# First mixture of experts: TensorE starts the next batch one chunk early, and its tokens are staged and routed some chunks sooner

## The chip, the cores and the metric

The kernel runs on one core of a Trainium2 chip. The metric is the device time of one execution in microseconds. The core's engines run side by side and wait for each other by semaphores: TensorE (PE in the profile, its weight loads PEld), VectorE (DVE), ScalarE (ACT), GpSimd (POOL) and SyncE (SP), which issues most DMA.

## What is computed

A small language model over 16 batches of 1,024 tokens with 64 features: an embedding with a convolution, then attention and a mixture of experts, twice over. The change lies in the first mixture of experts (its reference is cut to the core):

```python
def _L0_ffn_ref(x, Wr, br, ln_g, ln_b, W1, b1, W2, b2):
    xt = x.reshape(N, D)
    top_p, top_idx = jax.lax.top_k(softmax(xt @ Wr + br), 2)
    weights = top_p / top_p.sum(axis=-1, keepdims=True)
    xn = layernorm(xt)
    xe = xn[None, :, :] * ln_g[:, None, :] + ln_b[:, None, :]
    h = gelu(einsum('end,edh->enh', xe, W1) + b1[:, None, :])
    y = einsum('enh,ehd->end', h, W2) + b2[:, None, :]
    # out: for each token the two chosen experts' y, weighted
    ...
h = h + _L0_ffn_ref(_layernorm(h), ...)
```

There are 8 experts with 256 hidden features. The kernel computes all 8 for every token and weights them, with a weight of zero for those that are not chosen.

## The kernel before

`emit_moe0` (L844) has one program per engine. `turns` (L908) runs each program's `body(b, par)` for the 16 batches: body 0 is written out, bodies 1 to 14 are a loop of seven turns with two bodies each (the buffers alternate with `par`), and body 15 is written out. At the end of a turn each engine sets its semaphores back (`settle`) and branches.

**Chunks.** A batch is worked in `HT` = 16 chunks of 128 hidden features, two for each expert; term(e) belongs to chunks 2e and 2e+1. The text writes L1(c) for `layer1(c)` (L976): eight matmuls that write chunk c's hidden values for all 1,024 tokens into the PSUM tile `hps` number c mod 2, read from the tokens `xs[par]`. ScalarE then writes gelu(c) into `hid` (L1038). L2(c) is `layer2(c)` (L985): matmuls that add chunk c into `yps`; it waits for gelu(c). VectorE weights each finished expert into term(e) (L1212; for expert 0 straight into `acc`), and GpSimd adds term(e) to `acc` (L1087); that addition is called add(e) here.

**Order on TensorE (L1013).** For ht = 0 to 16: L1(ht), if there is one, then perhaps a side job, then L2(ht-1). So L1 runs one chunk ahead of L2 inside a batch, and the batch ends with L2(14), L2(15), followed by the next batch's L1(0), L1(1), L2(0). L2 of an expert's second chunk also waits for `y_read`: with one credit, L2(2e+1) waits until VectorE has read the result of expert e-1. So L2(9) needs term(3) to be done.

**Side jobs.** The table `SIDE` says at which ht TensorE does a side job into the one PSUM tile `side`, which VectorE must have read before the next one: "back" transposes the previous batch's `acc` back to be added to `h`; "tokens" 0 and 1 transpose the next batch's normalised tokens `xn` into `xs`; "router" multiplies the next batch's tokens with the router weights; "weights" transposes the routing weights `wt`. They stand at ht 2, 4, 5, 7 and 12. Each is short: a tokens or back job is four transposes.

**VectorE (L1194)** goes by the same ht: it reads side jobs, and at each even ht it computes a term. At the router's ht, `route_logits` finds the top two logits and their `gap`, the indices (`top_i`), and one-hot `pick` masks. `route_weights` (at ht 10, before that ht's term(4)) needs `e2` = e to the power of the gap, and ends in `wt`. At ht 3 `measure_mean` sums the previous batch.

**GpSimd (L1074)**: `stage(b+1)` normalises the next batch into `xn` at the head of the body (three tensor operations L1058 and a copy L1059). Then it adds the terms; ahead of add(2) it does `centre` (L1067) for the previous batch, ahead of add(3) it computes `e2` (L1063, called the power here) once the gap is there. Every operation of it waits for the one before.

**SyncE** stores the routing weights once they are in `wts`, and spreads them over the partitions with 16 DMAs into `wb`, for the next batch's terms.

Of the kernel before, what the change touches and what calls it, by code (L numbers as in the profile page):

```python
# [42 lines left out]
HT = EXPERTS * HC  # L43
# [98 lines left out]
def batch(tensor, b):  # L142

    return tensor[:, bass.ds(b * TILES, TILES)]
# [693 lines left out]
WS = 64.0  # L838
TE = TILES * EXPERTS

SIDE = {2: ("back", 0), 4: ("tokens", 0), 5: ("tokens", 1), 7: ("router", 0), 12: ("weights", 0)}


def emit_moe0(nc, h_sb, stats, ident, w, spread):  # L844
    mean, var, r1, r2, s2 = (stats[:, i, :] for i in range(5))
    with ExitStack() as ctx:
# [35 lines left out]
        w_ready = s("w_ready")  # L882
        b1_ready = s("b1_ready")
        xn_ready = s("xn_ready")
        side_done = s("side_done")
        side_read = s("side_read", 1)
        xs_ready = s("xs_ready")
# [20 lines left out]
        def turns(eng, body):  # L908

            body(0, 0, prev=False)  # L910
            with eng.Fori(0, (NB - 2) // 2) as r:
                body(r * 2 + 1, 1, settle=False)
                body(r * 2 + 2, 0)
            body(NB - 1, 1, next=False)

        def due(ht, prev, next):

# [3 lines left out]
        @block.sync  # L921
        def _(sp):
            def spread_weights(par):
                sp.wait_ge(wts_ready.sem, wts_ready.take())
                sp.dma_start(spread[par].rearrange("e (t p) -> (e t) p", p=P), wts[par][:, :]).then_inc(wts_stored.sem, 16)
                sp.wait_ge(wts_stored.sem, wts_stored.take(16))
                for e in range(EXPERTS):
                    for half, rows in enumerate((UPPER, LOWER)):
                        src = spread[par, e, half * HALF:(half + 1) * HALF]
                        sp.dma_start(wb[par][rows, e, :], src.partition_broadcast(D)).then_inc(wb_loaded[e // 2].sem, 16)  # L930

            spread_weights(0)

            def body(b, par, prev=True, next=True, settle=True):
                if next:
                    spread_weights(1 - par)
                if settle:
                    for q in (wts_ready, wts_stored):
                        q.settle(sp)
            turns(sp, body)  # L940

        @block.tensor
        def _(pe):
            side_read.open(pe)
            y_read.open(pe)
            w.wait(pe)

            def fill_side(kind, n, par):

                if kind is None:  # L950
                    return
                if kind == "back":
                    pe.wait_ge(acc_ready.sem, acc_ready.take())
                if kind == "tokens" and n == 0:
                    pe.wait_ge(xn_ready.sem, xn_ready.take())
                if kind == "router":
                    pe.wait_ge(xs_ready.sem, xs_ready.take())
                if kind == "weights":
                    pe.wait_ge(wt_ready.sem, wt_ready.take())
                pe.wait_ge(side_read.sem, side_read.take())  # L960
                if kind == "back":
                    for j in range(TILES // 2):
                        last = nc.tensor.transpose(side[:, j * P:(j + 1) * P], acc[:, j * P:(j + 1) * P], ident[:, :])
                elif kind == "tokens":
                    for j in range(TILES // 2):
                        last = nc.tensor.transpose(side[:, j * P:(j + 1) * P], xn[:, n * TILES // 2 + j, :], ident[:, :])
                elif kind == "router":
                    for t in range(TILES):
                        out = side[:, t * EXPERTS:(t + 1) * EXPERTS]
                        nc.tensor.matmul(out, xs[par][:, t * P:(t + 1) * P], wrh[:, :], start=True, stop=False)  # L970
                        last = nc.tensor.matmul(out, xs[par][:, t * P:(t + 1) * P], wrl[:, :], start=False, stop=True)
                else:
                    last = nc.tensor.transpose(side[0:TE, 0:P], wt[:, :], ident[:, :])
                last.then_inc(side_done.sem, 1)

            def layer1(ht, par):  # L976
                for j in range(2):
                    cols = slice(j * HALF, (j + 1) * HALF)
                    for n, w1 in enumerate((w1h, w1l)):
                        for half in (UPPER, LOWER):  # L980
                            last = nc.tensor.matmul(hps[ht % 2][half, cols], w1[:, ht, half], xs[par][:, cols],  # L981
                                                    start=(n == 0), stop=(n == 1), skip_group_check=True)
                last.then_inc(h_done.sem, 1)

            def layer2(ht, par):  # L985
                expert, chunk = divmod(ht, HC)
                if chunk == HC - 1:
                    pe.wait_ge(y_read.sem, y_read.take())
                pe.wait_ge(gelu_done.sem, gelu_done.take())
                for half in range(2):  # L990
                    last = nc.tensor.matmul(yps[expert % 2][half * D:(half + 1) * D, :], w2_sb[:, ht, :],  # L991
                                            hid[ht % 2][:, half * HALF:(half + 1) * HALF], start=(chunk == 0),
                                            stop=(chunk == HC - 1), skip_group_check=True)
                if chunk == HC - 1:
                    last.then_inc(y_done.sem, 1)


            for ht in range(HT):
                expert, chunk = divmod(ht, HC)
                last = nc.tensor.matmul(hps[0][:, ht:ht + 1], w1f[0:D, expert, chunk * P:(chunk + 1) * P],  # L1000
                                        lnb_sb[0:D, expert:expert + 1], start=True, stop=True)
            last.then_inc(folded_v.sem, 1)
            pe.wait_ge(w_ready.sem, w_ready.take())

            def settle_all():
                for q in (xn_ready, w_ready, gelu_done, y_read, xs_ready, side_read, wt_ready, acc_ready):
                    q.settle(pe)

            for kind, n in SIDE.values():
                if kind != "back":  # L1010
                    fill_side(kind, n, 0)

            def body(b, par, prev=True, next=True, settle=True):  # L1013
                for ht in range(HT + 1):
                    if ht < HT:
                        layer1(ht, par)
                    fill_side(*due(ht, prev, next), 1 - par)
                    if ht:
                        layer2(ht - 1, par)
                if settle:  # L1020
                    settle_all()
            turns(pe, body)
            fill_side("back", 0, 0)

        @block.scalar
        def _(act):
# [3 lines left out]
                act.wait_ge(centred_done.sem, centred_done.take())  # L1030
                nc.scalar.activation(centred[:, :, :], centred[:, :, :], ACT.Square).then_inc(squared.sem, 1)

            def body(b, par, prev=True, next=True, settle=True):
                for ht in range(HT):
                    if ht == 8 and prev:
                        square()
# [10 lines left out]
        def _(pool):  # L1047
# [4 lines left out]
                ins.then_inc(pool_done.sem, 1)  # L1052
                pool.wait_ge(pool_done.sem, pool_done.take())

            def stage(b):
                x = xn[:, :, 0:D]
                for src, stat, op in ((batch(h_sb, b), mean, ALU.subtract), (x, r1, ALU.mult), (x, r2, ALU.mult)):
                    step(nc.gpsimd.tensor_tensor(x, src, wide(batch(stat, b), D), op))  # L1058
                nc.gpsimd.tensor_copy(xn[:, :, D:2 * D], x).then_inc(xn_ready.sem, 1)  # L1059

            def exp_gap():
                pool.wait_ge(gap_ready.sem, gap_ready.take())
# [5 lines left out]
                                        ALU.subtract).then_inc(centred_done.sem, 1)  # L1068

            def settle_all():  # L1070
                for q in (gap_ready, term_done, mean_done, pool_done):
                    q.settle(pool)

            stage(0)  # L1074
            exp_gap()

            def body(b, par, prev=True, next=True, settle=True):
                if next:
                    stage(b + 1)
                pool.wait_ge(term_done.sem, term_done.take())  # L1080
                for e in range(1, EXPERTS):
                    if e == 2 and prev:
                        centre(b - 1)
                    if e == 3 and next:
                        exp_gap()
                    pool.wait_ge(term_done.sem, term_done.take())
                    step(nc.gpsimd.tensor_tensor(acc[:, :], acc[:, :], term[e % 2][:, :], ALU.add))  # L1087
                    pool.sem_inc(term_free.sem, 1)
# [7 lines left out]
        def _(dve):  # L1096
# [6 lines left out]
            def read_side(kind, n, par, b):  # L1103
# [4 lines left out]
                if kind == "back":  # L1108
# [2 lines left out]
                    nc.vector.tensor_tensor(h, h, side[:, :].rearrange("p (j g d) -> p g j d", g=2, d=D),  # L1111
                                            ALU.add).then_inc(side_read.sem, 1)
                elif kind == "tokens":
                    x = xs[par][:, n * HALF:(n + 1) * HALF]
                    link(nc.vector.tensor_copy(x, side[:, :]))
                    nc.vector.tensor_tensor(x[D:P], side[D:P, :], x[D:P], ALU.subtract).then_inc(side_read.sem, 1)
# [74 lines left out]
                dve.wait_ge(squared.sem, squared.take())  # L1191
                nc.vector.reduce_sum(batch(var, b), centred[:, :, :], AX.X)

            def body(b, par, prev=True, next=True, settle=True):  # L1194
                for ht in range(1, HT + 1):
                    if ht == 3 and prev:
                        measure_mean(b - 1)
# [1 line left out]
                        measure_variance(b - 1)  # L1199
                    kind, n = due(ht, prev, next)  # L1200
                    read_side(kind, n, 1 - par, b - 1 if kind == "back" else b + 1)
                    if ht == 10 and next:
                        route_weights()
                    if ht % HC == 0:
                        e = ht // HC - 1
# [723 lines left out]
```

## Time and profile before

| what | us |
|---|---|
| median of 3 runs | 3097.99 |
| lowest and highest | 3097.36, 3102.77 |
| profiled execution, its own time | 3103.21 |
| its span in the trace | 3100.3 |

The page gives busy shares of the span: TensorE 90%, VectorE 69%, ScalarE 63%, GpSimd 35%. The first mixture of experts stands between about 1792 and 2338 us of the span. A row of a timeline starts with its start time and its duration in us; a bracket at its end says how long the engine had been idle before it, and what ended that. Consecutive matmuls are merged ("x4") and overlap, so their distance from start to start tells the pace, not their duration.

### The profile page before, as it was taken

The numbers are of one execution on the slowest core, as the hardware profiler recorded it, in microseconds if no ns is written. First come the engines' busy times: TensorE is split into PE (matmuls) and PEld (weight loads), VectorE is DVE, ScalarE is ACT, GpSimd is POOL, SyncE is SP. The second block draws the span as 40 slices with busy tenths as digits, with TensorE's granted clock in tenths as the row PEclk, the third lists the DMA queues.
The fourth block names the chain that finished last, engine by engine and source line by source line (L and its number), as shares of the span: only waits on it lengthen the run. The fifth ranks groups of instructions, "written<-read, shape, count | busy, mean of one in ns | idle before, by whom it ended". The sixth has DMA issues, their size and how long they took to land. (4 is left out here: it accounts for less than half of the span.)

```text
span 3100.3 us, 49133 instructions
## 1 busy us (share of the span) xinstructions
PE 2795.9 (90%) x18838; PEld 1120.9 (36%) x18838; DVE 2134.2 (69%) x3010; ACT 1939.4 (63%) x2843; POOL 1099.3 (35%) x1030
## 2 busy tenths in 40 slices
PE   6885999999999999999999669999997999999475
PEld 4442233333333333333333234444443554454221
DVE  3443988888988888888888855455444455555567
ACT  2233888888888888888889635555553434333153
POOL 5541332232233232233222234444443222222376
PEclk9995999999999999999999879999997999999688
DMA  7650111110111111111111011211210000000011
GB/s 192 178 149 21 42 39 27 37 41 22 39 41 30 30 41 29 32 41 34 27 41 35 7 56 56 78 60 62 76 56 0 1 0 0 0 0 0 7 54 48
DMA packets 81718, 133.74 MB, mean 43 GB/s; under 512 B 27202, under 2 KB 29379, under 8 KB 81667
## 3 DMA queue, kind: packets, MB, share of 16 engines
q1 hardware_dynamic: 69890, 91.09, 10.8%
q0 software_dynamic: 11776, 41.97, 4.7%
q8 instruction: 32, 0.52, 0.1%
q14 instruction: 20, 0.16, 0.0%
HBM read 77.93 MB, written 4.72 MB: 27 GB/s over the span
## 5 line engine op out<-in xcount | busy, mean ns | idle before, releaser
L717 DVE TENSOR_REDUCE nmax<-ring 128x1 f32<-128x1024 f32 x1024 | 1189.3, 1211 | 122.6 <-PE ring L654 121.5
L767 ACT ACTIVATE exps<-ring,nmax 128x1024 f32<-128x1024 f32 x1024 | 1140.3, 1114 | 201.8 <-DVE nmax L717 200.4
L668 PE MATMUL outT<-exps,vz 128*32 128x256 f32 x8192 | 640.6, 391 | 1.6 <-POOL vz L798 1.1
L654 PE MATMUL ring<-k_stack,q_stack 96*128 96x512 f16 x2048 | 619.0, 387 | 21.1 <-DMA k_stack<-split_lo 13.7
L798 POOL TENSOR_TENSOR vz<-v,rz 128x128 f32<-128x128 f32 x257 | 102.5, 399 | 1038.5 <-DVE rz L724 953.6
L1038 ACT ACTIVATE hid<-hps,b 128x1024 f32<-128x1024 f32 x256 | 283.2, 1113 | 219.9 <-PE hps L981 219.8
L668 PEld LDWEIGHTS outT<-exps,vz 128*32 128x32 f32 x8192 | 168.9, 108 | 419.2 <-issue 337.6
L1424 DVE TENSOR_SCALAR a<-sps 128x1024 f32<-128x1024 f32 x128 | 156.1, 1220 | 212.0 <-PE sps L1325 210.4
L1458 ACT ACTIVATE a<-a 128x1024 f32<-128x1024 f32 x128 | 135.3, 1057 | 253.5 <-DVE a L1424 253.5
L654 PEld LDWEIGHTS ring<-k_stack,q_stack 96*128 96x128 f16 x2048 | 120.7, 98 | 457.6 <-ACT exps L767 313.5
L991 PE MATMUL yps<-hid,w 128*64 128x512 f32 x1024 | 268.7, 603 | 13.2 <-ACT hid L1038 13.2
L1336 PE MATMUL ops<-a,v 128*128 128x512 f32 x512 | 243.5, 598 | 10.3 <-ACT a L1458 9.6
L1087 POOL TENSOR_TENSOR acc<-acc,term 128x512 f32<-128x512 f32 x112 | 142.5, 1273 | 246.3 <-DVE term L1212 246.3
L981 PE MATMUL hps<-xs,w1h 128*64 128x512 f16 x1024 | 199.6, 382 | 2.6 <-issue 2.5
L981 PE MATMUL hps<-xs,w1l 128*64 128x512 f16 x1024 | 199.2, 381 | 0.0
L767 ACT ACTIVATION_READ_ACCUMULATOR exps<-ring,nmax 128x1 f32 x1024 | 197.4, 193 | 0.0
L1212 DVE SCALAR_TENSOR_TENSOR term<-yps,b,wb 128x512 f32<-128x512 f32 x112 | 84.0, 750 | 113.9 <-PE yps L991 112.9
L245 POOL DMA_INDIRECT win<-in_table,idx x128 | 121.5, 949 | 87.9 <-PE psT L263 63.6
L682 PE MATMUL ring<-xT,w_qkv 64*128 64x512 f32 x256 | 131.8, 637 | 16.3 <-ACT exps L767 14.8
L1301 POOL TENSOR_TENSOR a_ql<-a_q,a_qh 128x1024 f16<-128x1024 f32 x16 | 42.0, 2628 | 282.2 <-DVE a_qh L1433 282.2
L263 PE MATMUL psT<-ident,win 128*128 128x128 f32 x640 | 92.8, 287 | 53.1 <-DVE winT L366 27.0
L366 DVE COPY winT<-psT 128x640 f32<-128x640 f32 x64 | 52.6, 823 | 127.6 <-PE psT L263 127.6
(233 smaller groups left out, 3555.2 us busy)
## 6 DMA issues: line engine op xcount, KB each, us to landing
wb<-m_spread SPq DMA_DIRECT2D x256, 128.0 KB, 3.0
q_stack<-split_hi SPq DMA_DIRECT2D x256, 64.0 KB, 2.0
k_stack<-split_hi SPq DMA_DIRECT2D x256, 64.0 KB, 2.0
q_stack<-split_lo SPq DMA_DIRECT2D x128, 64.0 KB, 2.0
k_stack<-split_lo SPq DMA_DIRECT2D x128, 64.0 KB, 2.0
out_h<-h SPq DMA_DIRECT2D x16, 256.0 KB
win<-in_table,idx POOLq DMA_INDIRECT x128, 3.9
w1f<-in_m_w SPq DMA_DIRECT2D x2, 512.0 KB
```

Source lines behind the costliest of these rows:

```text
L654: last = nc.tensor.matmul(tile[:, j * HALF:(j + 1) * HALF], q_st[e.group][:, e.head, e.tile * P:(e.tile + 1) * P], k_st[e.group][:, e.head ...
L668: last = nc.tensor.matmul(outT[h * DH:(h + 1) * DH, quarter], vz[:, e.n % EG, h * DH:(h + 1) * DH], e_sb[:, e.n % EG, h, quarter], start=f ...
L682: last = nc.tensor.matmul(tile[:, j * HALF:(j + 1) * HALF], weight[rows, col:col + P], xT[rows, j * HALF:(j + 1) * HALF], start=True, stop ...
L717: nc.vector.tensor_reduce(nmax[:, e.head:e.head + 1], ring[e.slot][:, :], axis=AX.X, op=ALU.max, negate=True).then_inc(max_done.sem, 1)
L767: nc.scalar.activation(e_sb[:, k, e.head, :], tile[:, :], ACT.Exp, bias=nmax[:, e.head:e.head + 1], scale=1.0, accum_out=zsum[:, k, e.head ...
L981: last = nc.tensor.matmul(hps[ht % 2][half, cols], w1[:, ht, half], xs[par][:, cols], start=(n == 0), stop=(n == 1), skip_group_check=True)
L991: last = nc.tensor.matmul(yps[expert % 2][half * D:(half + 1) * D, :], w2_sb[:, ht, :], hid[ht % 2][:, half * HALF:(half + 1) * HALF], sta ...
L1038: nc.scalar.activation(hid[ht % 2][:, :], hps[ht % 2][:, :], ACT.Gelu, bias=b1_sb[:, ht:ht + 1], scale=1.0 / WS).then_inc(gelu_done.sem, 1)
L1087: step(nc.gpsimd.tensor_tensor(acc[:, :], acc[:, :], term[e % 2][:, :], ALU.add))
L1336: last = nc.tensor.matmul(ops_[:, cols], v_sb[par][:, m * P:(m + 1) * P], a_sb[m % 2][:, cols], start=(m == 0), stop=(m == TILES - 1), ski ...
L1424: nc.vector.tensor_scalar(a_sb[m % 2][:, :], sps[m % 2][:, :], 0.0, S1 ** -0.5, ALU.max, ALU.mult).then_inc(relu_done.sem, 1)
L1458: nc.scalar.activation(a_sb[m % 2][:, :], a_sb[m % 2][:, :], ACT.Square).then_inc(a_ready.sem, 1)
```

## The change

The edits, all in `emit_moe0`:

- TensorE issues the next batch's L1(0) as the batch's seventeenth chunk: after L1(15) and L2(14), and before L2(15). The first batch's L1(0) is issued ahead of the bodies.
- The side jobs move: tokens from ht 4 and 5 to 1 and 3, router from 7 to 5, weights from 12 to 10. "back" stays at 2.
- `route_weights` moves from ht 10 (ahead of term(4)) to ht 8 (ahead of term(3)). The place of the power on GpSimd, ahead of add(3) and behind add(2), stays.
- GpSimd stages one batch further ahead: batch b+2 in body b, one of the four operations ahead of each of add(4) to add(7). A new semaphore `xn_free` keeps it from overwriting `xn` before TensorE has read it.
- The loop has six turns in place of seven; bodies 13, 14 and 15 are written out behind it.

```diff
-SIDE = {2: ("back", 0), 4: ("tokens", 0), 5: ("tokens", 1), 7: ("router", 0), 12: ("weights", 0)}
+SIDE = {1: ("tokens", 0), 2: ("back", 0), 3: ("tokens", 1), 5: ("router", 0), 10: ("weights", 0)}
...
         def turns(eng, body):
 
             body(0, 0, prev=False)
-            with eng.Fori(0, (NB - 2) // 2) as r:
+            with eng.Fori(0, (NB - 4) // 2) as r:
                 body(r * 2 + 1, 1, settle=False)
                 body(r * 2 + 2, 0)
-            body(NB - 1, 1, next=False)
+            body(NB - 3, 1, settle=False)
+            body(NB - 2, 0, stage=False)
+            body(NB - 1, 1, next=False, stage=False)
...
-                for ht in range(HT + 1):
+                for ht in range(1, HT + 1):
                     if ht < HT:
                         layer1(ht, par)
+                    elif next:
+                        layer1(0, 1 - par)
                     fill_side(*due(ht, prev, next), 1 - par)
-                    if ht:
-                        layer2(ht - 1, par)
+                    layer2(ht - 1, par)
                 if settle:
                     settle_all()
+            layer1(0, 0)
             turns(pe, body)
...
-            def stage(b):
+            def stage_part(b, n):
                 x = xn[:, :, 0:D]
-                for src, stat, op in ((batch(h_sb, b), mean, ALU.subtract), (x, r1, ALU.mult), (x, r2, ALU.mult)):
+                if n == 0:
+                    pool.wait_ge(xn_free.sem, xn_free.take())
+                if n == 3:
+                    nc.gpsimd.tensor_copy(xn[:, :, D:2 * D], x).then_inc(xn_ready.sem, 1)
+                else:
+                    src, stat, op = ((batch(h_sb, b), mean, ALU.subtract), (x, r1, ALU.mult), (x, r2, ALU.mult))[n]
                     step(nc.gpsimd.tensor_tensor(x, src, wide(batch(stat, b), D), op))
-                nc.gpsimd.tensor_copy(xn[:, :, D:2 * D], x).then_inc(xn_ready.sem, 1)
...
-                if next:
-                    stage(b + 1)
                 pool.wait_ge(term_done.sem, term_done.take())
                 for e in range(1, EXPERTS):
                     if e == 2 and prev:
                         centre(b - 1)
                     if e == 3 and next:
                         exp_gap()
+                    if e >= 4 and stage:
+                        stage_part(b + 2, e - 4)
                     pool.wait_ge(term_done.sem, term_done.take())
                     step(nc.gpsimd.tensor_tensor(acc[:, :], acc[:, :], term[e % 2][:, :], ALU.add))
...
                 elif kind == "tokens":
+                    if n == 1:
+                        dve.sem_inc(xn_free.sem, 1)
...
-                    if ht == 10 and next:
+                    if ht == 8 and next:
                         route_weights()
```

**TensorE, where one batch ends and the next begins, before** (L981 is a piece of L1, L991 of L2; the first row is L1(15)'s first):

```order
L981 MATMUL hps1<-xs1,w1h 64x512 x2
L981 MATMUL hps1<-xs1,w1l 64x512 x2
L981 MATMUL hps1<-xs1,w1h 64x512 x2
L981 MATMUL hps1<-xs1,w1l 64x512 x2
L991 MATMUL yps1<-hid0,w2 64x512 x2
L991 MATMUL yps1<-hid1,w2 64x512 x2
L981 MATMUL hps0<-xs0,w1h 64x512 x2
```

The same place in the changed kernel (L984 and L994 are its L1 and L2):

```order
L984 MATMUL hps1<-xs1,w1l 64x512 x2
L994 MATMUL yps1<-hid0,w2 64x512 x2
L984 MATMUL hps0<-xs0,w1h 64x512 x2
L984 MATMUL hps0<-xs0,w1l 64x512 x2
L984 MATMUL hps0<-xs0,w1h 64x512 x2
L984 MATMUL hps0<-xs0,w1l 64x512 x2
L994 MATMUL yps1<-hid1,w2 64x512 x2
L984 MATMUL hps1<-xs0,w1h 64x512 x2
```

The next batch's L1(0), from `xs0`, moved between L2(14) and L2(15).

**VectorE around the router, before** (the first row is term(1); `term0` in the fifth row is term(2)):

```order
L1212 SCALAR_TENSOR_TENSOR term1<-yps1,b2,wb1 128x512
L1115 CAST xs0<-side 128x512
L1116 TENSOR_TENSOR xs0<-side,xs0 64x512
L1212 SCALAR_TENSOR_TENSOR term0<-yps0,b2,wb1 128x512
L1127 ISA
L1127 TENSOR_TENSOR logits<-side,stats 128x64
L1130 SCALAR_TENSOR_TENSOR logits<-logits,br 128x64
L1133 MAX top<-logits 128x8 x8
L1135 TENSOR_TENSOR gap<-top 128x8
L1137 MAX_INDEX top_i<-top,logits 128x8 x8
```

And in the changed kernel, again from term(1) on:

```order
L1227 SCALAR_TENSOR_TENSOR term1<-yps1,b2,wb1 128x512
L1142 ISA
L1142 TENSOR_TENSOR logits<-side,stats 128x64
L1145 SCALAR_TENSOR_TENSOR logits<-logits,br 128x64
L1148 MAX top<-logits 128x8 x8
L1150 TENSOR_TENSOR gap<-top 128x8
L1152 MAX_INDEX top_i<-top,logits 128x8 x8
L1154 CAST top_f<-top_i 128x16
L1156 TENSOR_TENSOR pick<-iota,top_f 128x64 x2
L1227 SCALAR_TENSOR_TENSOR term0<-yps0,b2,wb1 128x512
L1163 TENSOR_SCALAR den<-e2 128x8
```

The router's work now stands ahead of term(2), and `den`, which opens `route_weights`, directly behind it.

**GpSimd, from add(1) of a body in the loop, before:**

```order
L1087 TENSOR_TENSOR acc<-acc,term1 128x512
L1067 ISA
L1067 TENSOR_TENSOR m0_centred<-h,stats 128x512
L1087 TENSOR_TENSOR acc<-acc,term0 128x512
L1063 TENSOR_TENSOR e2<-euler,gap 128x8
L1087 TENSOR_TENSOR acc<-acc,term1 128x512
L1087 TENSOR_TENSOR acc<-acc,term0 128x512
```

And in the changed kernel:

```order
L1100 TENSOR_TENSOR acc<-acc,term1 128x512
L1076 ISA
L1076 REGISTER_ALU
L1076 TENSOR_TENSOR m0_centred<-h,stats 128x512
L1100 TENSOR_TENSOR acc<-acc,term0 128x512
L1072 TENSOR_TENSOR e2<-euler,gap 128x8
L1100 TENSOR_TENSOR acc<-acc,term1 128x512
L1068 ISA
L1068 REGISTER_ALU
L1068 TENSOR_TENSOR xn<-h,stats 128x8x64
L1100 TENSOR_TENSOR acc<-acc,term0 128x512
```

The power still stands between add(2) and add(3); one staging operation has come between add(3) and add(4).

## Rows read from the trace of the kernel before

**Rows 1.** The page's head: the span of the profiled execution.

```profile
span 3100.3 us, 49133 instructions
```

**Rows 2.** Waits of TensorE, 1818 to 2332 us: total us, times, longest.

```profile
PE yps L991 <- ACT hid L1038: 13.2, 32, 1.1
```

**Rows 3.** Timeline, end of a loop turn's first body: L2(14), gelu(15), L2(15), L1(0), L1(2).

```profile
2008.24 1.03 PE L991 MATMUL yps<-hid,w 128*64 128x512 f32 x4
...
2008.45 1.11 ACT L1038 ACTIVATE hid<-hps,b 128x1024 f32<-128x1024 f32 x1 [0.61 <-PE hps L981]
...
2009.70 1.08 PE L991 MATMUL yps<-hid,w 128*64 128x512 f32 x4 [0.44 <-ACT hid L1038]
...
2010.59 0.41 PE L981 MATMUL hps<-xs,w1h 128*64 128x512 f16 x2
...
2013.76 0.39 PE L981 MATMUL hps<-xs,w1h 128*64 128x512 f16 x2
```

**Rows 4.** Timeline of TensorE, the turn's last body: L2(14), L2(15), L1(0).

```profile
2040.24 1.03 PE L991 MATMUL yps<-hid,w 128*64 128x512 f32 x4
2041.71 1.08 PE L991 MATMUL yps<-hid,w 128*64 128x512 f32 x4 [0.44 <-ACT hid L1038]
2043.18 0.41 PE L981 MATMUL hps<-xs,w1h 128*64 128x512 f16 x2 [0.39 <-issue]
```

**Rows 5.** Timeline, L2(0) of the first batch.

```profile
1820.14 1.08 PE L991 MATMUL yps<-hid,w 128*64 128x512 f32 x4 [1.06 <-ACT hid L1038]
```

**Rows 6.** Timeline of TensorE, one body: first router matmul; L2(11), behind the weights job.

```profile
2025.55 0.18 PE L970 MATMUL side<-wrh,xs 128*128 128x8 f16 x1
...
2035.03 1.08 PE L991 MATMUL yps<-hid,w 128*64 128x512 f32 x4
```

**Rows 7.** Timeline of VectorE in the same body, from the previous batch's mean to term(4).

```profile
2018.26 0.17 DVE L1187 TENSOR_SCALAR stats<-stats  x1
...
2024.86 0.75 DVE L1212 SCALAR_TENSOR_TENSOR term<-yps,b,wb 128x512 f32<-128x512 f32 x1 [1.38 <-PE yps L991]
...
2027.08 0.64 DVE L1133 MAX8 top<-logits 128x8 f32<-128x8 f32 x8
2027.76 0.17 DVE L1135 TENSOR_TENSOR gap<-top 128x8 f32<-128x8 f32 x1
...
2029.27 0.36 DVE L1141 TENSOR_TENSOR pick<-iota,top_f 128x64 f32<-128x64 f32 x2
2029.67 0.75 DVE L1212 SCALAR_TENSOR_TENSOR term<-yps,b,wb 128x512 f32<-128x512 f32 x1
2030.56 1.24 DVE L1148 TENSOR_SCALAR den<-e 128x8 f32<-128x8 f32 x1
2031.83 0.20 DVE L1149 RECIPROCAL tw<-den 128x8 f32<-128x8 f32 x1
...
2032.81 0.74 DVE L1212 SCALAR_TENSOR_TENSOR term<-yps,b,wb 128x512 f32<-128x512 f32 x1
```

**Rows 8.** Timeline of GpSimd in the same body: centre, add(2), the power, add(3).

```profile
2023.61 1.04 POOL L1067 TENSOR_TENSOR m_centred<-h,stats 128x512 f32 x1 [0.37 <-POOL acc L1087]
2025.69 1.28 POOL L1087 TENSOR_TENSOR acc<-acc,term 128x512 f32<-128x512 f32 x1 [1.04 <-DVE term L1212]
2028.01 1.65 POOL L1063 TENSOR_TENSOR e<-euler,gap 128x8 f32<-128x8 f32 x1 [1.04 <-DVE gap L1135]
2030.50 1.26 POOL L1087 TENSOR_TENSOR acc<-acc,term 128x512 f32<-128x512 f32 x1 [0.84 <-DVE term L1212]
```

**Rows 9.** Timeline ahead of the first batch: the power, den, GpSimd's staging, tw.

```profile
1809.46 1.68 POOL L1063 TENSOR_TENSOR e<-euler,gap 128x8 f32<-128x8 f32 x1 [12.79 <-DVE gap L1135]
...
1811.25 0.94 DVE L1148 TENSOR_SCALAR den<-e 128x8 f32<-128x8 f32 x1 [0.17 <-POOL e L1063]
...
1812.24 2.22 POOL L1058 TENSOR_TENSOR xn<-xn,stats 128x512 f32<-128x512 f32 x2
...
1812.46 0.84 DVE L1150 TENSOR_TENSOR tw<-e,tw 128x8 f32<-128x8 f32 x1
```

More of the change, by code:

```diff
@@ L884, in emit_moe0 @@
         xn_ready = s("xn_ready")
+        xn_free = s("xn_free0", 1)
         side_done = s("side_done")
@@ L932, in _, with body @@
             spread_weights(0)
-            def body(b, par, prev=True, next=True, settle=True):
+            def body(b, par, prev=True, next=True, settle=True, stage=True):
                 if next:
@@ L1011, in _, with body @@
                     fill_side(kind, n, 0)
-            def body(b, par, prev=True, next=True, settle=True):
-                for ht in range(HT + 1):
+            def body(b, par, prev=True, next=True, settle=True, stage=True):
+                for ht in range(1, HT + 1):
                     if ht < HT:
                         layer1(ht, par)
+                    elif next:
+                        layer1(0, 1 - par)
                     fill_side(*due(ht, prev, next), 1 - par)
-                    if ht:
-                        layer2(ht - 1, par)
+                    layer2(ht - 1, par)
                 if settle:
                     settle_all()
+            layer1(0, 0)
             turns(pe, body)
@@ L1031, in square, with body @@
                 nc.scalar.activation(centred[:, :, :], centred[:, :, :], ACT.Square).then_inc(squared.sem, 1)
-            def body(b, par, prev=True, next=True, settle=True):
+            def body(b, par, prev=True, next=True, settle=True, stage=True):
                 for ht in range(HT):
@@ L1070, in settle_all, with body @@
             def settle_all():
-                for q in (gap_ready, term_done, mean_done, pool_done):
+                for q in (gap_ready, term_done, mean_done, pool_done, xn_free):
                     q.settle(pool)
-            stage(0)
+            xn_free.open(pool)
+            for n in range(4):
+                stage_part(0, n)
             exp_gap()
-            def body(b, par, prev=True, next=True, settle=True):
-                if next:
-                    stage(b + 1)
+            for n in range(4):
+                stage_part(1, n)
+            def body(b, par, prev=True, next=True, settle=True, stage=True):
                 pool.wait_ge(term_done.sem, term_done.take())
@@ L1192, in measure_variance, with body @@
                 nc.vector.reduce_sum(batch(var, b), centred[:, :, :], AX.X)
-            def body(b, par, prev=True, next=True, settle=True):
+            def body(b, par, prev=True, next=True, settle=True, stage=True):
                 for ht in range(1, HT + 1):
```

## The prediction

> **What bounds the kernel now.** I read four views, in this order. The page sets the scale: a span of 3100.3 us [rows 1], of which the first mixture of experts takes some 540, in 16 batches of about 32 us. The waits of TensorE in that stretch come next: only one waits on another engine, L2 on gelu, 32 times, 13.2 us in total [rows 2]. That is two waits per batch, so TensorE bounds this stretch, and its idle time sits where a batch ends. The timeline of that place shows why [rows 3]: gelu(15) ends at 2008.45 + 1.11 = 2009.56, L2(15) starts 0.14 later, and with nothing issued ahead TensorE had run dry for 0.44. The next L1(0) starts behind it and its gelu is late again for L2(0). Last, the timelines of VectorE and GpSimd around the router [rows 7, 8] show what the moved side jobs depend on. In a body of before, none of it makes TensorE wait.
>
> **What the early L1(0) saves.** The steady pace of a chunk is 1.72 us: gelu runs 1.11 and idles 0.61 [rows 3]. From L2(14) to L1(2) before takes 2013.76 - 2008.24 = 5.52 us [rows 3] for two and a half chunks of work, which at the steady pace are 4.30. L1(0) between L2(14) and L2(15) gives both gelus their usual cover, so each of the 15 boundaries gives back 1.22: 18.3 us.
>
> Seven boundaries are also the end of a turn. There L1(0) starts 43.18 - 41.71 = 1.47 behind L2(15) instead of 0.89 [rows 3, 4]: 0.58 more for setting semaphores back and branching. With the waits gone the early dispatch may hide a part: L1(0) came 1.61 behind gelu(15)'s end, and in the new order that gelu ends 1.32 behind L2(14), so the next L1 could start at 2.93 where its turn comes at 2.58, 0.35 of loss. So six remaining turns keep 0.35 to 0.58 each, 2.1 to 3.5; I take 2.8, the middle, against 7 x 0.58 = 4.1 paid before: 1.3 gained. In the first batch TensorE idled 1.06 ahead of L2(0) [rows 5]; the first tokens job now falls there, worth 0 to 1.06, taken as 0.5. **Gain: 18.3 + 1.3 + 0.5 = 20.1 us** (19 to 21.5).
>
> **What the moved routing costs.** The number and length of the side jobs stay. Staging is hidden: GpSimd idles 0.84 and 1.04 ahead of two additions even in the busy part of the body [rows 8], each piece is about 1.04 (two staging operations took 2.22 [rows 9]), and it runs where GpSimd waits for a term; a term's buffer is needed two experts later, so an addition that is a microsecond late holds nobody. The distance from the router job to the weights job stays five chunks too (5 to 10, before 7 to 12). But one chain between them gets longer. Before, the power stood free: gap ready, power at once, and den only behind term(3) [rows 7, 8]. Now GpSimd may start the power only behind add(2), add(2) needs term(2), and term(2) stands on VectorE behind the whole router work. Then VectorE stands at den waiting for the power, and **term(3) is queued behind that wait**; L2(9) needs term(3) read.
>
> Count from the router's first matmul, R = 2025.55. Undisturbed, the L2 behind the weights job starts at 2035.03 [rows 6], R + 9.48; it was L2(11) and is now L2(9). The new chain:
>
> - The term behind the router work started at 2029.67, R + 4.12 [rows 7]. A hold of 0.49 comes on top (next paragraph): R + 4.61, ending 0.75 later at 5.36.
> - add(2) starts 0.08 behind (30.50 against 29.67 + 0.75) and takes 1.28 [rows 7, 8]: 6.72.
> - GpSimd's next operation follows 0.37 behind an addition and the power takes 1.65 [rows 8]: 8.74.
> - den follows the power by 0.11 (1811.25 against 1809.46 + 1.68) [rows 9]: 8.85. It took 1.24 before, but it ended at 2031.80, just behind add(3)'s end at 2031.76 [rows 7, 8]; GpSimd is now idle there, and a free operation of this kind and shape took 0.17 [rows 7]. With the 0.03 gap to the reciprocal: 9.05.
> - term(3) starts 0.98 behind the reciprocal (2032.81 - 2031.83) and takes 0.74 [rows 7]: 10.77. TensorE starts about 0.14 behind its release, as behind gelu [rows 3]: 10.91.
>
> So L2(9) starts 10.91 - 9.48 = **1.43 us late** in each body, and nothing catches up behind it.
>
> The hold: in the new order term(1) stands where term(2) stood (2024.86, R - 0.69 [rows 7]), so add(1) runs from R + 0.14 as add(2) did, and centre, 0.37 behind it, from R + 1.79 to R + 2.83 [rows 8]. VectorE's gap is due at R + 2.21 [rows 7], inside it. Ahead of the first batch tw, of gap's shape with two inputs from SBUF, took 0.84 while GpSimd staged, against gap's free 0.17, and ended (1813.30) about when the first of the two merged GpSimd operations did (1812.24 + 1.04) [rows 7 to 9]. So gap ends at about 2.83 + 0.04 = 2.87 instead of 2.38. The first batch has no centre: its stall is 0.94. **Loss: 14 x 1.43 + 0.94 = 21.0 us.**
>
> The Trainium skill, page "SBUF — State Buffer", section "Who interferes with whom", states that VectorE instructions with two SBUF inputs share a read port with GpSimd and that whoever comes first holds it for the whole instruction, while one with a single input outside the two-port modes is free. By that rule gap is held and the MAX8 in front of it is not. One row goes against "the whole instruction": two pick operations with two SBUF inputs ran 0.36 in the middle of the power [rows 7, 8], so not every GpSimd operation holds. If centre held as little as the power does, the sum would be that of the first rival below.
>
> **Sum.** -20.1 + 21.0 = +0.9 us. Against the profiled execution's own 3103.2 us that is 3104.1; it ran 5.2 above the median, as a profiled one may, and the difference carries over: 3098.0 + 0.9 = **3098.9 us**. The error of this case is some 0.2 us on each of 15 stalls, 3 us, and 1 us on the gain: 3095 to 3103.
>
> **The rivals.**
>
> First, the gap is not held. For it speaks that pick was not; against it, that centre has the shape of the staging that held tw. Then every stall is 0.94: 15 x 0.94 = 14.1, -20.1 + 14.1 = -6.0, **3092.0 us**, at the edge of what can be told.
>
> Second, on the slower side: centre holds the MAX8 operations too. They run from R + 1.53 in 0.64 [rows 7], so some five of eight (0.40) would still be due when centre starts; gap would end at 2.83 + 0.04 + 0.40 + 0.17 = 3.44, a hold of 1.06 and a stall of 2.00. 14 x 2.00 + 0.94 = 28.9, +8.8, **3106.8 us**. It decides for slower once centre costs the router chain more than about 0.85 a body. No row shows a MAX8 beside such an operation; it has one input, which speaks against.
>
> Third, den's 1.24 is its own and not the addition's doing: 1.07 more for each of 15 bodies, 16 us, **3115 us**. Its end within 0.04 of the addition's speaks against it.
>
> Fourth, the chain doesn't reach TensorE, because the power comes out as free as before or L2(9) has more room than I count: only the gain is left, **3078 us**. The order on both engines speaks against it. That the early L1(0) does not do what it says (gelu still late at the boundary) is the mirror of this and would leave the loss alone, 3119 us; gelu(15) ends 1.32 behind L2(14) where L2(15) is due at 1.72, so I give it little.
>
> **Chances.** Forecast 0.56, no hold 0.15, MAX8 held 0.14, den's own length 0.04, no stall 0.07, no gain 0.04. A measurement of this kernel can tell about 0.2%, 6.2 us. Faster by more than that: no stall, half of the no-hold case, a little of the forecast's tail: 0.17. Slower by more: most of the MAX8 case, the two small ones and a tail: 0.22. Within: 0.61. The range takes in the first two rivals with their 3 us: 3089 to 3110.
>
> **What the profile after would show.** The waits of TensorE on gelu drop from 32 to about two or three. A new wait on VectorE appears once per body, at L2(9) or the weights job just ahead, some 1.4 us, about 0.9 in the first batch. den shows an idle time that the power ends, and a duration near 0.17. gap takes about 0.66 instead of 0.17, MAX8 stays at 0.64 for eight. add(2) is followed by the power within 0.4. A body takes about 32.2 us instead of 32.0 (2008.24 to 2040.24 [rows 3, 4], less 1.22, plus 1.43), and about 0.4 more at a turn. I would be wrong if TensorE had no wait at ht 10, if side jobs at ht 1 to 3 came too close for VectorE, or if VectorE's own end of a turn, now ahead of a tokens job, delayed it.

## The result and the profile after

| | before | after |
|---|---|---|
| median of 22 runs each, us | 3098.23 | 3094.55 |
| profiled execution, its span, us | 3100.3 | 3094.5 |

The ratio after to before is 0.9985, with a 95% interval of 0.9979 to 0.9992: 3.7 us less where 0.9 more was forecast, a small gain clear of the noise. One of the 22 runs before was a slow one of 3292.7 us, and the ratio goes by the fast runs alone. 0.15% is inside the 0.2% that the prediction called "within", but the direction was wrong. The two profiled spans also differ ahead of the changed stage, where versions with the same code reach the first L2(0) up to 7.5 us apart from trace to trace. So they are compared inside it: from the first batch's L2(0) to the last batch's L2(15) it was 509.8 us (1820.14 to 2329.97) and is 506.1 (1816.89 to 2323.00), 3.7 less, as much as the medians differ by.

The waits of TensorE in that stretch (us in total, times, longest), as in [rows 2]:

```profile
PE side L976 <- DVE wt L1169: 8.6, 15, 0.6
PE yps L994 <- DVEq L1230: 5.4, 15, 0.4
...
PE yps L994 <- ACT hid L1043: 0.4, 1, 0.4
```

The waits on gelu went from 32 to 1, and two new ones came, each once in each of 15 bodies: the weights job (L976) waits for `wt`, and the L2 behind it (L994) for `y_read`, which VectorE sets at L1230 behind term(3).

TensorE at the end of a batch inside a turn, changed kernel, as in [rows 3]: L2(14), L2(15), the tokens job at ht 1.

```profile
2004.53 1.03 PE L994 MATMUL yps<-hid,w 128*64 128x512 f32 x4
...
2006.25 1.03 PE L994 MATMUL yps<-hid,w 128*64 128x512 f32 x4
...
2008.07 0.66 PE L969 MATMUL side<-ident,xn 128*128 128x128 f32 x4
```

L2(15) follows L2(14) by 1.72 us, the undisturbed pace of two halves of a chunk; no row has an idle bracket. At the end of a turn, as in [rows 4]:

```profile
2038.16 1.03 PE L994 MATMUL yps<-hid,w 128*64 128x512 f32 x4
2039.35 0.41 PE L984 MATMUL hps<-xs,w1h 128*64 128x512 f16 x2 [0.16 <-issue]
...
2043.02 0.63 PE L966 MATMUL side<-ident,acc 128*128 128x128 f32 x4 [0.16 <-DVE xs L1131]
```

L1(1) follows L2(15) by 1.19 in place of 0.86, so 0.33 of the turn's end still shows. The back job then waits for VectorE, which reads the tokens job late behind its own end of the turn.

TensorE from the router's first matmul over L2(8) and the weights job to L2(9) and L2(10), as in [rows 6]:

```profile
2017.17 0.18 PE L973 MATMUL side<-wrh,xs 128*128 128x8 f16 x1
...
2024.60 1.03 PE L994 MATMUL yps<-hid,w 128*64 128x512 f32 x4
...
2027.12 0.30 PE L976 MATMUL side<-ident,wt 128*64 128x128 f32 x1 [0.63 <-DVE wt L1169]
2027.78 1.08 PE L994 MATMUL yps<-hid,w 128*64 128x512 f32 x4 [0.36 <-DVEq L1230]
...
2029.55 1.03 PE L994 MATMUL yps<-hid,w 128*64 128x512 f32 x4
```

R is now 2017.17, and L2(9) stands at R + 10.61 where the undisturbed time is R + 9.48: 1.13 us late. VectorE and GpSimd in that body show the chain, as in [rows 7] and [rows 8]. VectorE:

```profile
2018.72 0.65 DVE L1148 MAX8 top<-logits 128x8 f32<-128x8 f32 x8
2019.40 0.65 DVE L1150 TENSOR_TENSOR gap<-top 128x8 f32<-128x8 f32 x1
...
2021.78 0.75 DVE L1227 SCALAR_TENSOR_TENSOR term<-yps,b,wb 128x512 f32<-128x512 f32 x1
2025.74 0.17 DVE L1163 TENSOR_SCALAR den<-e 128x8 f32<-128x8 f32 x1 [3.21 <-POOL e L1072]
2025.95 0.20 DVE L1164 RECIPROCAL tw<-den 128x8 f32<-128x8 f32 x1
...
2026.93 0.75 DVE L1227 SCALAR_TENSOR_TENSOR term<-yps,b,wb 128x512 f32<-128x512 f32 x1
```

GpSimd:

```profile
2018.97 1.04 POOL L1076 TENSOR_TENSOR m_centred<-h,stats 128x512 f32 x1 [0.37 <-POOL acc L1100]
2022.61 1.27 POOL L1100 TENSOR_TENSOR acc<-acc,term 128x512 f32<-128x512 f32 x1 [2.60 <-DVE term L1227]
2024.07 1.65 POOL L1072 TENSOR_TENSOR e<-euler,gap 128x8 f32<-128x8 f32 x1 [0.18 <-POOL acc L1100]
2027.75 1.27 POOL L1100 TENSOR_TENSOR acc<-acc,term 128x512 f32<-128x512 f32 x1 [2.04 <-DVE term L1227]
```

These rows are centre, add(2), the power and add(3). In the bodies written out behind the loop, centre's row has a shorter wait:

```profile
2244.09 1.04 POOL L1076 TENSOR_TENSOR m_centred<-h,stats 128x512 f32<-128x512 f32 x1 [0.18 <-POOL acc L1100]
```

In the first body shown, gap takes 0.65 and ends 0.04 behind centre's end (2020.01); MAX8, which ran into the same centre, still takes 0.65 for eight. den sits idle for 3.21 until the power is there and then takes 0.17. Every link stands where the prediction put it, but the power starts 0.18 behind add(2), not 0.37, and den 0.02 behind the power, not 0.11.

### The profile page after: what moved, and what is told of

It reads as the page before. It is cut to its first block and busy times, and to the rows that moved or that the text cites. A ratio compares the mean times of both kernels' runs of the same rounds, so it can differ in the third digit from the quotient of the medians.

```text
span 3094.5 us, 49197 instructions
## 1 busy us (share of the span) xinstructions
PE 2788.6 (90%) x18838; PEld 1123.9 (36%) x18838; DVE 2124.1 (69%) x3010; ACT 1941.2 (63%) x2843; POOL 1099.4 (36%) x1030
## 5 line engine op out<-in xcount | busy, mean ns | idle before, releaser
L994 PE MATMUL yps<-hid,w 128*64 128x512 f32 x1024 | 267.3, 600 | 5.8 <-DVEq L1230 5.4
L984 PE MATMUL hps<-xs,w1h 128*64 128x512 f16 x1024 | 198.8, 382 | 0.9 <-issue 0.8
L984 PE MATMUL hps<-xs,w1l 128*64 128x512 f16 x1024 | 198.7, 381 | 0.0
L809 POOL TENSOR_TENSOR split_lo<-split_in,split_hi 128x1024 f16<-128x1024 f32 x64 | 136.5, 2132 | 5.0
```

The lines of the kernel that those rows point to most:

```text
L809: nc.gpsimd.tensor_tensor(lo[i][:, :], split_in[i][:, :], hi[i][:, :], ALU.subtract).then_inc(split_done.sem, 1)
```

## The experiments

The theory (A): the early L1(0) gains about 20 us, and the stall at L2(9) and the weights job, set by the chain router, held gap, term(2), add(2), power, den, term(3), gives about 16 back. The rivals: the gain is small and the chain costs nothing (B); the chain is there but the wait for the power is not what sets it (C). The ratios below are to the kernel before, from runs on the same chip; "stretch" is that from the first L2(0) to the last L2(15), 509.8 us before and 506.1 after.

**The early L1(0) alone.** The kernel before with one edit, `SIDE`, staging and routing as they were:

```diff
-                for ht in range(HT + 1):
+                for ht in range(1, HT + 1):
                     if ht < HT:
                         layer1(ht, par)
+                    elif next:
+                        layer1(0, 1 - par)
...
+            layer1(0, 0)
             turns(pe, body)
```

> The kernel before with one edit: TensorE issues the next batch's L1(0) between L2(14) and L2(15). Side jobs, staging and routing stay where they were. Theory A (the early L1(0) gains about 20 us and the moved routing chain gives 17 of them back): about 20 us faster than before, near 3078, since xs is ready long before the end of a body and nothing waits at ht 12. Rival B (the early L1(0) itself gains only the 3.7 us seen, the routing chain costs nothing): about 3094. No stall at the weights job; the waits on gelu gone.

Measured: ratio 0.9948 (0.9934 to 0.9962), 16 us less; the stretch is 493.0 us, 16.9 less. B is out: one edit brings four times what the whole change brings. Compared with the 20 expected, some 3 us are missing, and the timeline of TensorE and GpSimd at a turn's end has them: L2(1), the tokens job and the staging ahead of it.

```profile
2039.16 1.03 PE L991 MATMUL yps<-hid,w 128*64 128x512 f32 x4
...
2041.27 0.66 PE L966 MATMUL side<-ident,xn 128*128 128x128 f32 x4 [0.22 <-POOL xn L1061]
```

```profile
2037.04 1.04 POOL L1060 TENSOR_TENSOR xn<-h,stats 128x512 f32 x1 [0.99 <-POOLq L66]
...
2040.60 0.61 POOL L1061 COPY xn<-xn 128x512 f32<-128x512 f32 x1
```

With the boundary shorter, staging at the head of the body is no longer ready for the tokens job at ht 4: at a turn's end the job is 0.28 late (2041.27 against 2039.16 + 1.83, the distance where nothing is late), and 0.13 inside a turn (2009.82 against 2007.86 + 1.83 there). Seven of each make 2.9 us. So staging earlier, as the change does, is worth about 3 us once L1(0) is early. My expectation had held that "nothing waits" there.

**The moved jobs alone.** The changed kernel with TensorE's loop from ht 0, as before:

> The changed kernel with TensorE's early L1(0) taken back; side jobs, staging and routing stay moved. Theory A: the stall of 1.13 us a body at the weights job and L2(9) stays (+17), and both waits on gelu at the end of a batch return, but the tokens job now stands in the second of them and hides about 0.5 of itself, 15 x 0.5 = 8: about +9 on before, near 3107. Rival B: within 1 or 2 us of before, 3098.

Measured: ratio 1.0023 (1.0014 to 1.0033), about 7 us slower than before. The stretch is 517.1 us, 7.3 longer than before. The rest of the change is a loss by itself. A body shows the three waits that A names: at the weights job, at L2(9), and at the boundary on gelu, only once now, since the tokens job fills the second boundary wait. In the whole stretch 18 waits on gelu are left of 32, 8.1 us:

```profile
2006.68 0.30 PE L976 MATMUL side<-ident,wt 128*64 128x128 f32 x1 [0.62 <-DVE wt L1167]
2007.34 1.08 PE L994 MATMUL yps<-hid,w 128*64 128x512 f32 x4 [0.36 <-DVEq L1228]
2017.47 1.08 PE L994 MATMUL yps<-hid,w 128*64 128x512 f32 x4 [0.44 <-ACT hid L1041]
```

**The weights two chunks later.** The changed kernel with

```diff
-SIDE = {..., 5: ("router", 0), 10: ("weights", 0)}
+SIDE = {..., 5: ("router", 0), 12: ("weights", 0)}
...
-                    if ht == 8 and next:
+                    if ht == 10 and next:
                         route_weights()
```

> The changed kernel with the weights job at ht 12 in place of 10 and route_weights at ht 10 in place of 8, so that term(3) is no longer queued behind the wait for the power. Theory A: no stall at L2(9) or at the weights job, 15 x 1.13 = 17 us less than the changed kernel, near 3078. Rival B: as the changed kernel, 3094.5.

Measured: ratio 0.9936 (0.9921 to 0.9950), 20 us less than before. The stretch is 489.9 us, and in the waits of TensorE no body waits for `wt` or `y_read`. That takes away the queue behind the wait for the power.

**The power ahead of add(2).** The changed kernel with

```diff
-                    if e == 3 and next:
+                    if e == 2 and next:
                         exp_gap()
```

> The changed kernel with the power on GpSimd ahead of add(2) in place of add(3); nothing else. Theory A: the power then needs only the gap (R + 2.9) and is done before term(2); den follows term(2) directly but meets add(2) and is held by it as in the kernel before (1.2 us in place of 0.17), which still leaves wt at about R + 7.9 and term(3) read by R + 8.7, ahead of R + 9.48: no stall, near 3078. Rival C (den's wait for the power is not the cause, but VectorE's own length of the router work): the stall stays, 3094.

Measured: ratio 0.9936 (0.9922 to 0.9950), the same 20 us, with the router and weights jobs where the change put them; the stretch is 490.4 us. C is out: the length of the router work on VectorE is unchanged here, and the stall is gone. One number in the edit decides. The timeline of the two engines shows the order and den's hold coming back, off the path:

```profile
2017.22 1.65 POOL L1072 TENSOR_TENSOR e<-euler,gap 128x8 f32<-128x8 f32 x1
...
2018.88 0.75 DVE L1227 SCALAR_TENSOR_TENSOR term<-yps,b,wb 128x512 f32<-128x512 f32 x1
2019.71 1.28 POOL L1100 TENSOR_TENSOR acc<-acc,term 128x512 f32<-128x512 f32 x1 [0.84 <-DVE term L1227]
2019.77 1.25 DVE L1163 TENSOR_SCALAR den<-e 128x8 f32<-128x8 f32 x1
```

den took 0.17 with GpSimd idle in the changed kernel and takes 1.25 beside add(2).

**centre out of the router's way.** The changed kernel with centre ahead of add(4) and its square at chunk 12:

```diff
-                    if e == 2 and prev:
+                    if e == 4 and prev:
                         centre(b - 1)
...
-                    if ht == 8 and prev:
+                    if ht == 12 and prev:
                         square()
```

> The changed kernel with centre moved from ahead of add(2) to ahead of add(4), and ScalarE's square of it from chunk 8 to chunk 12, so that GpSimd works on nothing while VectorE computes the gap. Theory A (centre holds the gap operation, 0.65 in place of 0.17 us, and that goes into the stall one to one): gap back to 0.17, the stall 1.13 to about 0.65, 14 x 0.48 = 6.7 us less than the changed kernel: about 10.4 under the kernel before, ratio 0.9966. Rival (the hold is there but hidden): as the changed kernel, 0.9988.

Measured: ratio 0.9966 (0.9954 to 0.9979), the expected value; that all its digits agree is luck, with an interval of that width. Groups of instructions in the stretch, first of the changed kernel, then of this one (count, busy us, mean ns):

```profile
L1150 DVE TENSOR_TENSOR gap<-top 128x8 f32<-128x8 f32 x15 | 8.9, 591 | 0.5
```

```profile
L1150 DVE TENSOR_TENSOR gap<-top 128x8 f32<-128x8 f32 x15 | 2.6, 173 | 0.5
```

The gap operations lost 6.3 us of busy time, the stretch 6.5 us (499.6 against 506.1) and the kernel 0.19%, 6 us: the hold went into the path one to one.

**The power twice.** The changed kernel with

```diff
             def exp_gap():
                 pool.wait_ge(gap_ready.sem, gap_ready.take())
+                step(nc.gpsimd.tensor_tensor(e2[:, :], euler[:, :], gap[:, :], ALU.pow))
                 nc.gpsimd.tensor_tensor(e2[:, :], euler[:, :], gap[:, :], ALU.pow).then_inc(e2_ready.sem, 1)
```

> The changed kernel with the power computed twice in a row on GpSimd, 0.18 + 1.65 us more each time. Theory A (the chain from the router through the power to term(3) sets L2(9)): each of 15 stalls grows by the whole 1.83, 27.5 us, and as much again once ahead of the first batch (1.8): about 25.6 over the kernel before, ratio 1.0083. Rival (other limits hold L2(9) too): clearly less, a few us.

Measured: ratio 1.0111 (1.0095 to 1.0126), 34 us over before where 26 were expected. In a body, L2(9) went from R + 10.61 to R + 12.30 (2052.94 - 2040.64), 1.69 for a chain that is 1.72 longer (the second power follows after 0.07, not 0.18), so nothing else sets L2(9) there. Over the stretch, 542.2 us against the changed kernel's 506.1, the 15 longer stalls make 25.5 of the 36.1 us; the other 10.7 are another effect, described in the last section.

**term(3) ahead of route_weights.** The changed kernel with `route_weights` at ht 8 moved behind the term, so that only the weights job depends on the power:

```diff
-                    if ht == 8 and next:
-                        route_weights()
...
                         dve.drain().then_inc(y_read.sem, 1)
+                    if ht == 8 and next:
+                        route_weights()
```

> The changed kernel with route_weights behind term(3) in place of ahead of it; nothing else. L2(9) then does not wait for term(3), but the weights job still waits for wt. Without any hold by GpSimd the stall would shrink from 1.13 to the 0.70 of wt alone, 6.4 us less than the changed kernel, ratio 0.9967. Theory A with the hold: add(3) is now released early and follows the power directly, so it runs under route_weights and holds tw until it ends, about 1.0 us; wt ends at about R + 10.7 in place of 9.9, the stall is about 1.5 to 1.6: 6 to 7 us more than the changed kernel, ratio about 1.001.

Measured: ratio 1.0086 (1.0072 to 1.0100). The direction is that of the hold, since without it this version would have been faster than the changed kernel; the size is five times what I had worked out. VectorE in one body:

```profile
2038.97 1.23 DVE L1163 TENSOR_SCALAR den<-e 128x8 f32<-128x8 f32 x1 [1.03 <-POOL e L1072]
2040.23 0.20 DVE L1164 RECIPROCAL tw<-den 128x8 f32<-128x8 f32 x1
2040.47 0.17 DVE L1165 TENSOR_TENSOR tw<-e,tw 128x8 f32<-128x8 f32 x1
2040.67 1.13 DVE L1167 TENSOR_TENSOR pick<-pick,tw 128x64 f32<-128x64 f32 x2
```

GpSimd beside it:

```profile
2038.91 1.26 POOL L1100 TENSOR_TENSOR acc<-acc,term 128x512 f32<-128x512 f32 x1
2040.54 1.04 POOL L1068 TENSOR_TENSOR xn<-h,stats 128x512 f32 x1 [0.37 <-POOL acc L1100]
```

add(3) did not leave 0.18 behind the power: its wait was already met, so it started at once, 0.06 ahead of den, and held den for its whole length. The staging operation then held pick. That is 1.06 + 0.77 = 1.83 us of holds on top of the 0.70 that the expectation has for `wt` alone, and the stall is 2.54 us, not 1.5.

**No turns.** The power ahead of add(2), and all bodies written out:

```diff
-            with eng.Fori(0, (NB - 4) // 2) as r:
+            for r in range((NB - 4) // 2):
                 body(r * 2 + 1, 1, settle=False)
                 body(r * 2 + 2, 0)
```

> The power ahead of add(2), as in that run before, and all 16 bodies written out in place of six loop turns. Theory A: no stall at the weights job (-20 us on the kernel before), and the end of a turn, 0.33 us on TensorE and about 0.17 at the back job behind it, is gone: 6 x 0.5 = 3 us more, near 0.9926. The address work of GpSimd's operations in the loop is gone too, which is off TensorE's path. Rival: the longer code has to be fetched and costs more than the turns; then no gain on the version with the loop, or a loss.

Measured: ratio 0.9918 (0.9904 to 0.9931), median 3074.8 us, 25 us under the kernel before and the fastest version here. The stretch is 487.5 us, against 490.4 with turns, 2.9 less. But 0.56 of this lies in the first batch's L2(0), which in the trace of the version with turns ran at half the clock, behind the 7.4 us in which TensorE waited for the first `wt` (columns as explained in the last section):

```profile
1819.90:1820.90 1.00, 1.00 (x5) 0.36 (x6) 0.83 (x2) 0.85 (x1) 0.00 (x0) 0.50 0.68 191
```

The 12 bodies of the loop took 372.5 us with turns and 370.2 written out. So six turns cost 2.3 us, 0.4 each and not the 0.5 expected; the semaphores are set back behind every second body in both. The changed kernel's trace lost 0.2 us in the first L2(0) in the same way. The longer code shows no cost.

## Why the prediction was wrong

- **What bounds, and the gain of the early L1(0): right.** The stretch fell by 3.7 us in spite of the stalls, which in this trace sum to 16.0: 12 bodies at 1.13, the first at 0.65, and the two written out behind the loop at 0.92. So the gain was 19.7 us against 20.1 predicted. With all bodies written out and no stall, every second body takes 30.78 us where one without a turn's end took 32.00 before: the 1.22 of the prediction. The turn's end kept 0.33 on TensorE, near the lower bound of 0.35, and 0.22 more at the back job (2043.02 against 2040.92 + 1.88), which the prediction had named as a way to be wrong but not priced; 0.55 in all, inside its range of 0.35 to 0.58, but above the middle of it that the sum took. With all bodies written out most of the back job's lateness stays (0.15 of some 0.20 between L2(0) and L2(1)), so that part goes with setting the semaphores back and not with the branch.
- **The place and cause of the new stall: right.** L2(9) behind term(3) behind the wait for the power; gap held for 0.48 (0.49 predicted), MAX8 free, den 0.17. term(2) came at R + 4.61 and add(2) at R + 5.44, as written. Taking the power or the weights out of that order removes the stall, and taking centre away removes 6 us of it.
- **The step that failed is the power's start, and with it den's: "GpSimd's next operation follows 0.37 behind an addition", "den follows the power by 0.11".** Measured: 0.18 and 0.02. The 0.37 was read from centre, whose operands depend on the loop's batch number; inside the loop their addresses are worked out between the addition and centre (the ISA and REGISTER_ALU rows in the order of the changed kernel). The power's operands are fixed. The trace after has both on one engine: centre 0.37 behind an addition inside the loop and 0.18 behind one in the bodies written out, both as shown above. With all bodies written out it is 0.18 each of the 14 times. The 0.11 was read ahead of the first batch, where VectorE had finished its operation before den only 0.06 ahead of the power's end; the changed kernel has 0.11 there again, and 0.02 to 0.03 in all 15 bodies, where VectorE had been waiting. That is 0.19 + 0.09, and 0.03 at the end of the chain, 0.3 a body. In the 12 bodies of the loop it makes 3.6 us and in the first 0.3. The two bodies behind the loop had stalls 0.5 shorter each, 1.0 us, since there centre too follows add(1) after 0.18 and gap was held only 0.28 (it takes 0.45). The loss was thus 16.0 and not 21.0, the gain 0.4 smaller than predicted: together the 4.6 us between +0.9 and -3.7. The mechanism held, and the term that was too large is this loss.
- **The rivals.** "No hold" would have given 3092.0, closer to the measured 3094.6 than the forecast, for a wrong reason: the hold is there, and its absence was tried (0.9966). The MAX8 rival and den's own length are refuted by their rows, "no stall" by the waits, and its mirror, no gain, by the early L1(0) alone. By the Trainium skill, page "SBUF — State Buffer", section "Who interferes with whom", gap, with two inputs from SBUF, contends with a GpSimd instruction that reads SBUF, and MAX8, with one, does not. The trace agrees (gap 0.65 in place of 0.17, MAX8 0.65 for eight and 0.64 before). The power goes against it: two pick operations with two inputs from SBUF took 0.36 in its middle [rows 7, 8], and 0.36 as well in the changed kernel, where GpSimd was idle.
- **The forecast as a sum of two large terms.** Each was within 1 us (gain) and 5 us (loss) of the truth, but their difference was the result, so an error of 0.3 us a body turned its sign. The 3094.6 lies just below the 3095 to 3103 that the forecast's own case allowed, and inside the whole range of 3089 to 3110; the stated direction did not survive the error.

## What to carry to other kernels

When a change moves a producer and its consumer by the same number of steps, look at what each engine's own queue puts between them: here the five chunks from router to weights were kept, and yet the power slipped behind an addition that depends on a term behind the router. Putting one operation of GpSimd in front of its neighbour was worth 16 us, four times the change itself. When reading a start-up gap off a trace, take it from an operation with the same kind of operands, since addresses that depend on a loop counter cost time of their own.

## What the runs showed that was not expected

**A longer stall can cost up to 1.7 us more in clock.** Where the power is doubled or term(3) goes first, TensorE is idle for 2.3 to 2.5 us, and in some bodies it comes back at the lower of its two clock levels, 1.2 in place of 2.4 GHz. Time of each engine in windows around that place in the version with term(3) first (window, its us, busy us and count of PE, PEld, DVE, ACT and POOL, then PEclk, the granted clock as a share of 2.4 GHz, DMA share, GB/s):

```profile
2037.00:2039.00 2.00, 2.00 (x18) 0.94 (x16) 0.78 (x2) 1.39 (x2) 1.82 (x3) 1.00 0.00 0
...
2042.20:2044.20 2.00, 2.00 (x7) 0.59 (x9) 0.28 (x1) 0.00 (x0) 0.00 (x0) 0.54 0.06 16
2044.20:2046.20 2.00, 2.00 (x12) 0.89 (x10) 0.75 (x1) 0.16 (x1) 0.83 (x1) 0.60 0.05 17
2046.20:2049.00 2.80, 2.80 (x22) 1.19 (x20) 0.37 (x1) 2.07 (x2) 1.49 (x2) 1.00 0.59 203
```

And TensorE there, from the weights job to L2(10):

```profile
2042.16 0.30 PE L976 MATMUL side<-ident,wt 128*64 128x128 f32 x1 [2.44 <-DVE wt L1169]
2042.39 1.98 PE L994 MATMUL yps<-hid,w 128*64 128x512 f32 x4
2044.15 0.64 PE L984 MATMUL hps<-xs,w1h 128*64 128x512 f16 x2
...
2045.83 1.03 PE L994 MATMUL yps<-hid,w 128*64 128x512 f32 x4
```

L2(9) to L2(10) takes 3.44 us there against 1.77 in the changed kernel, 1.67 more on top of the stall. In this trace 5 of 15 such stalls end so and cost 1.3 to 1.7 us each, 7.4 in all; with the doubled power it is 7 of 15, 1.2 to 1.7 each, the 10.7 us named above. Together with the larger stalls, which grew by 20.5, the five make 28 us. That is what the stretch grew by over the changed kernel (533.8 against 506.1), and near the 31 by which the ratios differ. Behind the changed kernel's own stalls (0.63 and 0.36 idle) no L2 is slow: L2(9) to L2(10) takes 1.77 in all 15 bodies. What decides between the bodies was not tried.

**A GpSimd operation that starts within 0.06 us ahead of VectorE's holds it for its whole length:** den took 1.23 in place of 0.17 us beside an addition of 1.26 (2038.97 against 2038.91). An operation of GpSimd whose wait is already met started with no gap at all (add(3) behind the power), so removing a wait there can bring such a collision about.
